# Cross-attention on 8 cores: third and fourth score step in two passes of parts, and VectorE's division taken out of its branch

**Profile.** How to read it: one execution, slowest core, us unless ns; L and a number is a source line. 1 busy time by engine, 2 the same in 40 slices (tenths; PEclk the granted TensorE clock), 3 DMA queues, 4 the chain that set the end, 5 groups by cost and what they waited for, 6 DMA issues and landing times.

```text
span 64.8 us, 1252 instructions; the slowest of 8 cores (63.1 to 64.8 us)
## 1 busy us (share of the span) xinstructions
PE 51.8 (80%) x404; PEld 26.1 (40%) x404; DVE 36.2 (56%) x90; ACT 36.3 (56%) x46; POOL 3.4 (5%) x10
## 2 busy tenths in 40 slices
PE   0899989998998889888898888989999399991000
PEld 0327635644445546545123332133333269980000
DVE  2000023679487289877899710069988878278400
ACT  2600205439779999999999999998000001942000
POOL 4200000000000000000000000000000000084000
PEclk9999999999999999999999999999999999999955
DMA  0699998940000000000000000000000000000720
GB/s 0 161 302 183 186 145 142 278 185 0 0 0 0 10 0 5 0 0 0 0 0 5 0 0 5 10 5 5 0 0 0 0 10 0 0 10 18 235 77 9
DMA packets 2011, 3.22 MB, mean 50 GB/s; under 512 B 208, under 2 KB 976, under 8 KB 2000
## 3 DMA queue, kind: packets, MB, share of 16 engines
q1 hardware_dynamic: 1856, 2.96, 19.0%
q10 hardware_dynamic: 144, 0.13, 0.6%
HBM read 2.56 MB, written 0.52 MB: 48 GB/s over the span
## 4 chain that ended last, share of the span: by engine, by line
PE 39%; ACT 20%; DVE 16%; issue 15%; DVEq 2%; POOL 1%; POOLq 0%; ACTq 0%
PE scores L293 19%; ACT probs L460 18%; PE pv L232 8%; PE pv L349 6%; PE pv L311 5%; DVE turned L599 3%; DVE gained L671 2%; ACT L429 2%; DVE x_low L582 2%; DVE x_high L576 2%; DVE context L610 1%; DVE contextT L617 1%; PE scores L332 1%; DVE result L680 1%; POOL rstd L761 1%
## 5 line engine op out<-in xcount | busy, mean ns | idle before, releaser
L460 ACT ACTIVATE probs<-scores 128x1024 f32<-128x1024 f32 (+1 forms) x34 | 31.3, 973 | 6.1 <-PE scores L293 5.4
L311 PE MATMUL pv<-probs,v_ones 128*32 128x512 f32 (+1 forms) x160 | 15.4, 512 | 1.3 <-DVE turned L599 1.3
L232 PE MATMUL pv<-inputs 128*128 128x256 f32 (+1 forms) x40 | 10.0, 380 | 0.0
L232 PEld LDWEIGHTS pv<-inputs 128*128 128x128 f32 x40 | 6.8, 203 | 4.7 <-issue 4.2
L293 PE MATMUL scores<-q_high,k_parts 32*128 32x512 f32 x48 | 6.1, 489 | 2.6 <-ACT probs L460 2.6
L311 PEld LDWEIGHTS pv<-probs,v_ones 128*32 128x32 f32 x160 | 4.6, 109 | 8.8 <-issue 7.9
L481 DVE TENSOR_SCALAR k_rows<-pv,inputs 128x128 f32<-128x128 f32 (+2 forms) x4 | 1.9, 484 | 9.0 <-PE pv L232 9.0
L429 ACT ACT_TABLE_LOAD x1 | 1.3, 1283 | 9.7 <-PE scores L340 9.7
L293 PEld LDWEIGHTS scores<-q_high,k_parts 32*128 32x128 f32 x48 | 2.6, 181 | 9.1 <-issue 9.1
L293 PE MATMUL scores<-q_rows,k_rows 16*128 16x512 f32 (+1 forms) x40 | 4.8, 551 | 0.9 <-ACT probs L460 0.4
L293 PE MATMUL scores<-q_low,k_parts 16*128 16x512 f32 x48 | 5.2, 393 | 0.0
(11 more groups left out here) (57 smaller groups left out, 53.4 us busy)
## 6 DMA issues: line engine op xcount, KB each, us to landing
inputs<-packed SPq DMA_DIRECT2D x5, 256.0 KB, 8.4
inputs<-packed SPq DMA_DIRECT2D x1, 388.0 KB, 3.8
inputs<-packed SPq DMA_DIRECT2D x1, 324.0 KB, 7.8
vectors<-vectors_in SPq DMA_DIRECT2D x1, 256.0 KB, 7.7
out<-result SPq DMA_DIRECT2D x1, 256.0 KB, 2.8
inputs<-packed SPq DMA_DIRECT2D x1, 128.0 KB, 7.9
vectors<-vectors_in SPq DMA_DIRECT2D x1, 128.0 KB, 8.7
out<-result ACTq DMA_DIRECT2D x1, 128.0 KB, 2.5
```

The costliest lines, as they stand in the source:

```text
L232: last = nc.tensor.matmul(bank, w[:, c], source[:, c], start=c == 0, stop=c == C - 1)
L311: last = nc.tensor.matmul(context_bank(g, q0, q1)[LANES * j:LANES * (j + 1)], v_ones[:, kt, GROUP * g + j, :], probs[:, n % PROBS, j, q0:q ...
L460: nc.scalar.activation(to, of, ACT.Exp, scale=SCORE_SCALE).then_inc(probs_ready, 1)
```

**Timings so far.**

| what | value |
|---|---|
| median of 3 runs, us | 66.46 (66.05 to 73.72) |
| the profiled execution's own time, us | 66.46 |
| its span, us | 64.8 (63.1 to 64.8 over the cores) |
| granted TensorE clock over the cores | 0.972 to 0.992 |
| TensorE busy, us | 51.8 (80%) |
| VectorE busy, us | 36.2 (56%) |
| ScalarE busy, us | 36.3 (56%) |
| chain that ended last, by engine | TensorE 39%, ScalarE 20%, VectorE 16%, issue 15% |

**Task.**

```python
Q = (query @ Wq.T + bq).reshape(B, Sq, 16, 16).transpose(0, 2, 1, 3)
K = (key_value @ Wk.T + bk).reshape(B, Skv, 16, 16).transpose(0, 2, 1, 3)
V = (key_value @ Wv.T + bv).reshape(B, Skv, 16, 16).transpose(0, 2, 1, 3)
scores = jnp.einsum('bhqd,bhkd->bhqk', Q, K) / np.sqrt(16)
attn = jax.nn.softmax(scores, axis=-1)
context = jnp.einsum('bhqk,bhkd->bhqd', attn, V).transpose(0, 2, 1, 3).reshape(B, Sq, 256)
x = context @ W_o.T + b_o + query
mu = jnp.mean(x, axis=-1, keepdims=True)
var = jnp.mean(jnp.square(x - mu), axis=-1, keepdims=True)
return (x - mu) / jnp.sqrt(var + 1e-5) * ln_gamma + ln_beta
```

**Modification.**

- Steps 2 and 3 (the last two key tiles of group 0) use operands in parts, in two passes, as the later groups do. For this `k_parts`, `q_high` and `q_low` hold four groups instead of three, and VectorE prepares group 0's as well (of the keys only the second half).
- Two biases of the first block move from VectorE to ScalarE, behind the exponentials of units 0 and 1.
- VectorE runs all divisions and the layer norm once, outside any branch; it loads the flag between the two halves of the last group's division, and only the general path is left inside the `If`, behind the layer norm. Two steps of that general path go to ScalarE.
- ScalarE runs one `Square` on a spare column right behind its branch.
- The order of two VectorE steps is exchanged (`begin_output(0, (2, 3))` and `normalize_group(0, 1)`). TensorE's order of work is as it was.

```diff
@@ -99,8 +99,8 @@
         k_rows, q_rows = sb("k_rows", [P, BLOCKS, S]), sb("q_rows", [P, BLOCKS, S])
         k_twice, q_twice = sb("k_twice", [P, S]), sb("q_twice", [P, S])
         k_lower = sb("k_lower", [P, S], F32R)
-        k_parts = sb("k_parts", [P, GROUPS - 1, S], F32R)
-        q_high, q_low = sb("q_high", [P, GROUPS - 1, S], F32R), sb("q_low", [P, GROUPS - 1, S], F32R)
+        k_parts = sb("k_parts", [P, GROUPS, S], F32R)
+        q_high, q_low = sb("q_high", [P, GROUPS, S], F32R), sb("q_low", [P, GROUPS, S], F32R)
         v_ones = sb("v_ones", [P, T, HEADS, 2 * DK])
         probs = sb("probs", [P, PROBS, GROUP, S])
         peaks = sb("peaks", [P, 2, BLOCKS])
@@ -174,13 +174,13 @@
 
         out_rows = out.rearrange("(t p) d -> p t d", p=P)
 
-        def head_terms(g, j):
+        def head_terms(g, j, kt):
 
             rows, upper = slice(LANES * j, LANES * (j + 1)), slice(LANES * j, LANES * j + DK)
-            if g == 0:
+            if g == 0 and kt < 2:
                 return ((k_rows[upper, 0], q_rows[upper, 0]),)
-            return (k_parts[rows, g - 1], q_high[rows, g - 1]), (k_parts[upper, g - 1], q_low[upper, g - 1])
+            return (k_parts[rows, g], q_high[rows, g]), (k_parts[upper, g], q_low[upper, g])
 
         def score_bank(u, j):
             return scores[:, (2 * u + 1 + j // 2) % SLOTS, j % 2, :]
@@ -276,20 +276,20 @@
                 n, half = UNITS[u]
                 g, kt = divmod(n, T)
                 q0, q1 = (0, S) if half is None else (half * HALF, (half + 1) * HALF)
-                if n < 3 and half != 1:
+                if n < 2 and half != 1:
                     pe.wait_ge(k_biased[n], 1)
                 if n == 0:
                     pe.wait_ge(q_biased[half], 1)
-                elif g and kt == 0:
-                    pe.wait_ge(q_spread, g)
-                    pe.wait_ge(k_spread, g)
+                elif n == 2 or g and kt == 0:
+                    pe.wait_ge(q_spread, g + 1)
+                    pe.wait_ge(k_spread, g + 1)
                 if u >= 1:
 
                     pe.wait_ge(probs_ready, 2 * u - 1)
-                terms = 2 if g else 1
+                terms = 1 if n < 2 else 2
                 for i in range(terms):
                     for j in range(GROUP):
-                        keys, queries = head_terms(g, j)[i]
+                        keys, queries = head_terms(g, j, kt)[i]
                         last = nc.tensor.matmul(score_bank(u, j)[:, 0:q1 - q0], keys[:, kt * P:(kt + 1) * P],
                                                 queries[:, q0:q1], start=i == 0, stop=i == terms - 1)
                         if i == terms - 1 and j % 2:
@@ -375,9 +375,11 @@
                     find_bound()
             for n in range(7, STEPS - T):
                 attend(n)
-            for half in range(2):
-                for n in range(STEPS - T, STEPS):
-                    attend(n, half)
+            for n in range(STEPS - T, STEPS):
+                attend(n, 0)
+
+            for n in range(STEPS - T, STEPS):
+                attend(n, 1)
             pe.wait_ge(x_split, 1)
             pe.wait_ge(centre_ready, 1)
             pe.wait_ge(context_low, 1)
...
@@ -439,9 +440,11 @@
             nc.scalar.activation(spare[:], minus_half[:], ACT.Exp)
 
             act.wait_ge(qk_bias_loaded, 16)
+            def biased(rows, bank, n):
+                return nc.scalar.activation(rows, bank, ACT.Identity, bias=qk_bias[:, n:n + 1])
+
             act.wait_ge(q_projected[Q0_FIRST], 1)
-            nc.scalar.activation(q_rows[:, 0, 0:HALF], q0_banks[0], ACT.Identity,
-                                 bias=qk_bias[:, Q0:Q0 + 1]).then_inc(q_biased[Q0_FIRST], 1)
+            biased(q_rows[:, 0, 0:HALF], q0_banks[0], Q0).then_inc(q_biased[Q0_FIRST], 1)
             for u, (n, half) in enumerate(UNITS):
                 if n >= PROBS:
                     act.wait_ge(probs_used, n - PROBS + 1)
@@ -458,22 +461,41 @@
                         of = scores[:, 0:2, :, part * HALF:(part + 1) * HALF]
                         to = probs[:, n % PROBS, :, part * HALF:(part + 1) * HALF].rearrange("p (a b) q -> p a b q", b=2)
                     nc.scalar.activation(to, of, ACT.Exp, scale=SCORE_SCALE).then_inc(probs_ready, 1)
+                if u == 0:
+                    act.wait_ge(q_projected[Q0_SECOND], 1)
+                    biased(q_rows[:, 0, HALF:S], q0_banks[1], Q0).then_inc(q_biased[Q0_SECOND], 1)
+                elif u == 1:
+                    act.wait_ge(k_projected[K0_REST], 1)
+                    biased(k_rows[:, 0, K0_SPANS[K0_REST]], k0_banks[K0_REST], K0).then_inc(k_biased[K0_REST], 1)
+
+            def finish(run):
+                mean_squares(run)
+                store(run)
+
+            def bring_table():
+
+                nc.scalar.activation(spare[:], minus_half[:], ACT.Square)
 
             act.wait_ge(bound_known, 1)
             flag = act.value_load(bounded[0:1, 0:1])
             with act.If(flag == 0):
-                mean_squares(0)
-                store(0)
+                bring_table()
+                finish(0)
                 for i in range(HEADS):
+                    act.wait_ge(row_max_ready, i + 1)
+                    nc.scalar.activation(minus_max[:], row_max[:], ACT.Identity, scale=-SCORE_SCALE).then_inc(minus_max_ready, 1)
                     act.wait_ge(minus_max_ready, i + 1)
                     for t in range(T):
                         nc.scalar.activation(row_probs[:, t], row_bank[t], ACT.Exp, scale=SCORE_SCALE,
                                              bias=minus_max[:, t:t + 1]).then_inc(row_probs_ready, 1)
-                mean_squares(1)
-                store(1)
+                    act.wait_ge(row_turned, i + 1)
+                    if i:
+                        act.wait_ge(row_used, i)
+                    nc.scalar.activation(row_probsT[:], row_banks, ACT.Identity).then_inc(row_copied, 1)
+                finish(1)
             with act.Else():
-                mean_squares(0)
-                store(0)
+                bring_table()
+                finish(0)
 
         @block.vector
         def _(dve):
@@ -486,10 +508,6 @@
                 dve.wait_ge(k_projected[i], 1)
                 add_bias(k_rows[:, 0, K0_SPANS[i]], k0_banks[i], K0).then_inc(k_biased[i], 1)
 
-            def second_half_queries():
-                dve.wait_ge(q_projected[Q0_SECOND], 1)
-                add_bias(q_rows[:, 0, HALF:S], q0_banks[1], Q0).then_inc(q_biased[Q0_SECOND], 1)
-
             def second_block_queries():
                 dve.wait_ge(q_projected[Q1_WHOLE], 1)
                 add_bias(q_rows[:, 1], q1_bank, Q1).then_inc(q_biased[Q1_WHOLE], 1)
@@ -501,23 +519,29 @@
             def lanes(g):
                 return [DK * (g % 2) + i % DK for i in range(LANES)]
 
+            def spread_span(g):
+
+                return slice(HALF if g == 0 else 0, S)
+
             def double_keys(g):
-                b = g // 2
+                b, span = g // 2, spread_span(g)
                 for i in (K1_WHOLE,) if b else (K0_FIRST, K0_SECOND, K0_REST):
                     dve.wait_ge(k_biased[i], 1)
-                if g > 1:
-                    dve.wait_ge(k_spread, g - 1)
-                nc.vector.stream_shuffle(k_twice[:], k_rows[:, b], lanes(g)).then_inc(k_doubled, 1)
+                if g:
+                    dve.wait_ge(k_spread, g)
+                nc.vector.stream_shuffle(k_twice[:, span], k_rows[:, b, span], lanes(g)).then_inc(k_doubled, 1)
 
             def mask_keys(g):
-                dve.wait_ge(k_doubled, g)
-                nc.vector.tensor_scalar(k_lower[:], k_twice[:], qk_bias[:, LOWER:LOWER + 1], None,
+                span = spread_span(g)
+                dve.wait_ge(k_doubled, g + 1)
+                nc.vector.tensor_scalar(k_lower[:, span], k_twice[:, span], qk_bias[:, LOWER:LOWER + 1], None,
                                         ALU.mult).then_inc(k_masked, 1)
 
             def part_keys(g):
-                dve.wait_ge(k_masked, g)
-
-                nc.vector.tensor_tensor(k_parts[:, g - 1], k_twice[:], k_lower[:].bitcast(F32),
+                span = spread_span(g)
+                dve.wait_ge(k_masked, g + 1)
+
+                nc.vector.tensor_tensor(k_parts[:, g, span], k_twice[:, span], k_lower[:, span].bitcast(F32),
                                         ALU.subtract).then_inc(k_spread, 1)
 
             def spread_keys(g):
@@ -528,15 +552,15 @@
                 b = g // 2
                 for i in (Q1_WHOLE,) if b else (Q0_FIRST, Q0_SECOND):
                     dve.wait_ge(q_biased[i], 1)
-                if g > 1:
-                    dve.wait_ge(q_spread, g - 1)
+                if g:
+                    dve.wait_ge(q_spread, g)
                 nc.vector.stream_shuffle(q_twice[:], q_rows[:, b], lanes(g)).then_inc(q_doubled, 1)
 
             def part_queries(g):
-                dve.wait_ge(q_doubled, g)
```

(68 more changed lines are left out.)

**Predicted.** ScalarE and TensorE alternating in the loop, then VectorE's division, were taken to bind. Parts 0.1 us, branch 1.3 us and part of the 1.28 us table load: end 2.0 us earlier, 64.3 us, range 63.4 to 65.4.

**Outcome.** Run time went down by 3.2%.

The changed kernel takes 64.24 us in the median of 4 runs (64.11 to 64.70) against 66.48 us for the kernel before on the same chip; the ratio is 0.9683, 95% interval 0.9615 to 0.9751. Medians are over all runs, while ratios and intervals use only the fast ones, since in some executions any kernel here is slower by some per cent. The profiled execution took 64.23 us, and its span on the slowest core is 62.6 us (61.5 to 62.6 over the cores).

What follows compares the result with a forecast made beforehand.

Steps and rivals of the forecast that it cites:

- The branch: VectorE ahead of its divisions: without it the third group's transpose starts ahead of TensorE, which no longer idles; 1.3 us.
- the third group's transpose: On VectorE behind the loop: predicted to start near 47.7 us, ahead of TensorE, which had idled 1.28 us for it.
- the 3.7 us: VectorE's time from 38.7 to 42.4 us, taken as the branch's cost, which made its chain late.
- The table load: ScalarE's 1.28 us load goes ahead of the first output row; only part comes through, as TensorE's rows pace the tail.
- The parts: Third and fourth step of the score loop: 0.8 us out of the loop, but only 0.1 us counted.
- this delay: First value bias on VectorE ends near 25.0 us, wanted at 24.3; pushes the scores behind TensorE's next projection back about 0.7 us.
- The ways to end slower: Two cases, another fetch at VectorE's end or its longer front delaying the scores: 66.3 us; chance of slower 0.03.
- the jump over the general path: At VectorE's end: skipping that path takes another fetch of 3 us that outlasts the stores; would end not faster, 66.3 us.
- a longer front: VectorE's added early work delays the scores by over a us; would end not faster, 66.3 us.

**Why the prediction was right.**

The main cause of the measured gain is that VectorE no longer pays for a branch over a long block ahead of its divisions. Before, 3.7 us or more passed from the comparison of the bound to the first transpose, and VectorE's chain, late by that, kept TensorE idle for 1.28 us ahead of the last value products. With the division put back inside the branch and the block at its old length, and all else as in the changed kernel, the last result came 1.38 us later and the kernel took 65.39 us (ratio 0.9833 to the kernel before), against 64.24 us for the changed one (0.9683) and 64.01 us on the same chip (0.9629) with the long block behind the layer norm. The early table load accounts for 0.56 us more and the operands in parts for 0.35 us, each measured by taking that piece alone out of the changed kernel: 1.38 + 0.56 + 0.35 = 2.29 of the 2.36 us by which the last result moved, against 66.48 - 64.24 = 2.24 us in time. The pieces that were forecast add up to 2.0 us, which from 66.46 gives 64.5 us; the 64.3 that was forecast lies a little below its own sum, and the parts brought 0.25 us more than they were given. That 64.3 and 64.24 agree so closely is in part luck.

Point by point:

- **The branch, 1.3 us predicted, 1.38 us measured.** The step was that without the branch the third group's transpose comes before TensorE wants it. It does. The transpose itself was put at 47.7 us on the clock of the kernel before, 39.5 us behind the first key bias (at 8.20 there), and started 40.27 us behind it (48.63 - 8.36): VectorE stood idle for 1.80 us ahead of the second group's transpose, waiting for that group's value products, for which the forecast start leaves too little time. It ended at 49.34. Before, the 80 value products ahead of those that need it took 7.08 us; begun at 42.84, they end about 49.9. So some 0.6 us of room was left, where the forecast had 1.7 (47.7 + 0.7 against 50.09, where TensorE had run out of products before). The 112 products ran on for 8.81 us without a gap, and the slip cost nothing.
- **What of the branch mattered.** The prediction took the 3.7 us as the cost of the branch and counted only its removal as the remedy; that the change also shortened the block had no term. The runs show a redundant pair: with the division inside the branch and the block short, the branch cost 1.31 us and the kernel took 64.12 us; with the division outside and the block long it took 64.01 us. Either half of the change alone does it, but for 0.16 us at the last result with the short block, and only with both undone does the loss come back. What the engine waits for behind the long block is told below.
- **The table load, predicted to come through only in part.** Right in mechanism and size. The prediction's terms leave 0.6 us for it (2.0 less 1.3 less 0.1), and with the load alone put back late the last result came 0.56 us later, since VectorE caught up at 0.99 us a row against TensorE's 1.26 (1.07 was forecast).
- **The parts, 0.1 us predicted, 0.35 us measured.** This is the term that was mis-sized. The first half of the mechanism held: the first value projection started 14.07 us behind the first key bias (22.43 - 8.36) against 14.80 before (23.00 - 8.20), close to the 0.8 us, and TensorE then waited 0.59 us for the first value bias. The step that failed is that this delay pushes the scores behind the projection back by 0.7 us. It pushed them back by 0.38: with the first two value biases moved ahead of their neighbours in VectorE's queue the second projection started 0.65 us sooner (16.08 us behind the key bias instead of 16.73), but the scores right behind it only 0.38 us sooner (17.38 instead of 17.76), mostly because without the delay TensorE stands 0.20 us there for the exponential. So 0.35 us of the lead stayed in the changed kernel, and with the wait gone the last result came another 0.36 us sooner, at 63.49 us in time.
- **The ways to end slower.** One was that the jump over the general path, now at VectorE's end, takes 3 us and outlasts the stores. It did not: on the slowest core the span ends 3.9 us behind the last result before, after, and with the long block at the end, where the instruction queue does move one packet more behind the last result. The other, a longer front that delays the scores by over a us, did not come about: the comparison came 0.36 us sooner.

What the engine waits for behind the branch is seen in the instruction queue q14. With the long block a packet of this queue moves inside VectorE's idle stretch of 3.54 us, on all eight cores, and so it does in the kernel before; with the short block, where the stretch is 1.31 us, none does, and VectorE has resumed before the next one comes. The Trainium skill, in "Runtime: NRT & Kernel Launch", section "Instruction fetch mechanics", says that instructions are fetched ahead in sequence only, and that a taken branch whose target isn't in the current window has to wait for a DMA fetch of its page. The traces agree with that: the long jump stands idle with a packet in the stretch, the short one without. That the 2.2 us between them are such a fetch is still argued and not shown, as no record names the engine that a packet is for, and VectorE resumed about 2 us behind the packet.

In "ScalarE: Activation LUTs", section "What ACT_TABLE_LOAD costs", the Trainium skill puts the load at about 1283 ns and a drain of about 1380 ns beside it. The load agrees (1.28 us). A second term of that size doesn't show here: with the load late the first square ran 1.97 us behind the start of its product against 0.69, which is the load alone. There ScalarE had been idle for 8.20 us ahead of it; but in the changed kernel the load starts at 45.00, right behind the last exponential, and the spare `Square` follows it at 46.30, so no drain shows there either. The measurement decides.

**What to carry to other kernels.**

A branch that is always taken the same way can still have a price, and on VectorE it was higher over the longer of two blocks: keep the rarely used block short, or put it behind the last work of the engine that feeds others, where stores hide it. A fixed cost moved off an engine is worth only what its consumer was idle for; here 3.7 us of VectorE's time were 1.38 us, and 1.28 us of ScalarE's were 0.56, because the waits behind each absorbed the rest. When a loop is made faster by loading the engine beside it, look at once for the next small operation that the loop waits for, and move that one up in the queue: two swaps of neighbours brought 0.36 us here, as much as the new operand format with its 0.35.

**What the runs showed of the hardware.**

- Jumping over some 80 instructions more on VectorE raised the time from the bound's comparison to the next operation from 1.46 us to between 3.68 and 3.99 us, over the eight cores. With the short block it varied by 0.01 us between cores (1.45 to 1.46), with the long one by 0.31 us.
- Without any branch it was 0.10 us, so loading the flag and jumping over the short block cost about 1.35 us. The load of the flag without its branch, which the changed kernel has between the two last divisions, shows there as 0.30 us of idle time that the profile puts down to "issue".
- On ScalarE no such cost shows. Its own skipped block is some 80 instructions longer in the changed kernel than in the two kernels with the long block on VectorE, and its table load, behind the branch, starts within 0.02 us of the end of the last exponentials with the longer block (45.00, the exponentials ending at 44.99) and with the shorter (46.50 and 46.48, on another core). What hides the jump there was not tested.
- The profile put the idle time behind the long branch down to TensorE's value products (3.54 and 3.74 us), and that behind the short branch to "issue" (1.31 us). The same branch appears under two names.
